# Second products four tiles behind the first ones instead of two, and a power as the pause between indirect transfers

### What does this kernel compute?

```python
x = x + 0.5 * _L0_ffn_ref(_layernorm(x), gate_w, gate_b, w1, b1, w2, b2, ln_g, ln_b)   # gelu mixture
x = x + _L0_attn_ref(_layernorm(x), ...)                                             # state-space layer
x = x + 0.5 * _L0_ffn_ref(_layernorm(x), ...)                                        # gelu mixture
x = x + 0.5 * _L1_ffn_ref(_layernorm(x), wg, w1, w3, w2)                             # swiglu mixture
x = x + _L1_attn_ref(_layernorm(x), ...)                                             # receptance layer
x = x + 0.5 * _L1_ffn_ref(_layernorm(x), ...)                                        # swiglu mixture
...
# gelu mixture, one expert: D = 128, F = 512
h = jax.nn.gelu(jnp.einsum('bsd,edf->bsef', x, w1) + b1, approximate=False)
expert_out = jnp.einsum('bsef,efd->bsed', h, w2) + b2
# swiglu mixture, one expert: H = 128, I = 256
h1 = jnp.einsum('th,eih->tei', x, w1)
h3 = jnp.einsum('th,eih->tei', x, w3)
y = jnp.einsum('tei,ehi->teh', jax.nn.silu(h1) * h3, w2)
```

### What does the change do?

`LAG` goes from 2 to 4, which is also the number of tiles in an iteration and of slots in `hid`: the second products of a tile are made right after the first products of the tile that has the same place in the next iteration. Outputs and stores follow two tiles later, and the last iteration ends with four second products. The second iteration of each stage is written out alone, outside the loop. The pause of GpSimd becomes a power instead of an addition, on the same 128x4 numbers.

```diff
-    LAG, RING = 2, 4
+    LAG, RING = 4, 4
...
-    assert ITERS * BODY == NTILES and E ** DIGITS <= 2 ** 24 and 2 * SET == BODY and LAG <= SET and LAG + BODY <= DIGITS
+    assert ITERS * BODY == NTILES and E ** DIGITS <= 2 ** 24 and 2 * SET == BODY and LAG == BODY == RING and LAG + BODY <= DIGITS
...
-                alone = [0, ITERS - 1, *ITER0[1:-1]]
+                alone = [0, ITERS - 1, *ITER0[1:-1], *(i0 + 1 for i0 in ITER0[:-1])]
...
                     first_products(s, j, i)
                     if not (first and j < LAG):
-                        second_products(s - LAG, (j - LAG) % BODY, expert_of(j), now if j >= LAG else was)
+                        second_products(s - LAG, j, expert_of(j), was)
...
                 if last:
                     for d in range(LAG):
-                        second_products(NTILES - LAG + d, BODY - LAG + d, expert_of(BODY + d), now)
+                        second_products(NTILES - LAG + d, d, expert_of(BODY + d), now)
...
-                    if (j - LAG) % SET == 0:
-                        k = (j - LAG) // SET - 1
-                        if not (first and k < 0):
+                    if j % SET == 0:
+                        k = j // SET - 3
+                        if not isinstance(i, int):
                             store(i * 2 + k, k % 2, kinds.index(was))
+                        elif i * 2 + k >= 0:
+                            store(i * 2 + k, k % 2, stage_of_iter((i * 2 + k) // 2))
...
-            for k in range(NTILES // SET - LAG, NTILES // SET):
+            for k in range(NTILES // SET - 3, NTILES // SET):
                 store(k, k % 2, len(kinds) - 1)
...
-                    if j % SET == SET - 1 and not (first and j < LAG):
-                        output(i * 2 + j // SET - 1, (j // SET + 1) % 2, i if j >= LAG else i - 1,
-                               experts[u * BODY + j - SET + 1:u * BODY + j + 1], now if j >= LAG else was)
+                    if j % SET == SET - 1 and not first:
+                        output((i - 1) * 2 + j // SET, j // SET, i - 1, experts[u * BODY + j - SET + 1:u * BODY + j + 1], was)
...
                 if last:
-                    output(NTILES // SET - 1, 1, ITERS - 1, experts[BODY:BODY + SET], now)
+                    for half in range(2):
+                        output(NTILES // SET - 2 + half, half, ITERS - 1, experts[BODY + half * SET:BODY + (half + 1) * SET], now)
...
-                rests.step(pool.tensor_tensor(pause[:, :], res["ones"][:, 0:SUB], res["neg_half"][:, 0:SUB], ALU.add))
+                rests.step(pool.tensor_tensor(pause[:, :], res["ones"][:, 0:SUB], res["neg_half"][:, 0:SUB], ALU.pow))
                 rests.settle()
```

### Where does the old version spend its time?

How to read it: one execution, slowest core, us unless ns; L and a number is a source line. 1 busy time by engine, 2 the same in 40 slices (tenths; PEclk the granted TensorE clock), 3 DMA queues, 4 the chain that set the end, 5 groups by cost and what they waited for, 6 DMA issues and landing times. The chain is left out here.

```text
span 1338.4 us, 28236 instructions
## 1 busy us (share of the span) xinstructions
PE 1016.6 (76%) x6835; PEld 851.4 (64%) x6836; DVE 768.0 (57%) x2839; ACT 559.3 (42%) x1653; POOL 754.6 (56%) x802
## 2 busy tenths in 40 slices
PE   2599988716757699997879586299879974599992
PEld 2599988713347699997768486134343434588882
DVE  4533335458685244664658344579968977465542
ACT  0356665537514366763333133252255131233441
POOL 2657483641026556776767675365626643776555
PEclk9899999958868799997989799599989986799996
DMA  8958786500004476764677486000000000578884
GB/s 228 297 184 262 235 267 211 170 20 0 0 12 169 160 227 232 232 221 146 216 223 229 139 274 195 14 0 0 1 0 0 0 0 17 189 259 264 269 270 135
DMA packets 198792, 199.71 MB, mean 149 GB/s; under 512 B 22212, under 2 KB 140310, under 8 KB 198678
## 3 DMA queue, kind: packets, MB, share of 16 engines
q1 hardware_dynamic: 123138, 136.22, 29.9%
q0 software_dynamic: 16384, 33.59, 8.8%
q10 hardware_dynamic: 59156, 28.57, 7.6%
HBM read 52.44 MB, written 49.02 MB: 76 GB/s over the span
## 5 line engine op out<-in xcount | busy, mean ns | idle before, releaser
L611 PE MATMUL gelu_hb<-gelu_xsT,gelu_weights 128*128 128x128 f32 x2208 | 307.2, 285 | 7.3 <-issue 6.9
L611 PEld LDWEIGHTS gelu_hb<-gelu_xsT,gelu_weights 128*128 128x128 f32 x2208 | 282.4, 200 | 8.9 <-issue 7.8
L708 ACT ACTIVATE gelu_hid<-gelu_hb,gelu_weights 128x128 f32<-128x128 f32 x736 | 210.2, 371 | 129.9 <-PE gelu_hb L611 117.9
L1190 POOL DMA_INDIRECT slots_x<-gelu_xn,gelu_index x176 | 173.0, 983 | 109.1 <-DVE gelu_index L921 58.9
L622 PE MATMUL gelu_ob<-w,gelu_hid 128*128 x1472 | 198.8, 279 | 1.2 <-DVE gelu_ys L961 1.1
L622 PEld LDWEIGHTS gelu_ob<-w,gelu_hid 128*128 128x128 f32 x1472 | 183.8, 196 | 1.7 <-issue 1.6
L961 DVE TENSOR_TENSOR gelu_ys<-gelu_ob,bias 128x128 f32<-128x128 f32 x184 | 51.5, 290 | 211.0 <-PE gelu_ob L622 197.8
L1851 POOL TENSOR_TENSOR rwkv_tw<-rwkv_tw,rwkv_qr 128x512 f32<-128x512 f32 x64 | 79.5, 1276 | 54.0 <-DVE rwkv_tw L1810 45.0
L602 PE MATMUL gelu_turn<-ident,gelu_xs 128*128 128x128 f32 x276 | 58.7, 297 | 66.2 <-DMA gelu_xs<-slots_x 58.5
L611 PE MATMUL swiglu_hb<-swiglu_xsT,swiglu_weights 128*128 128x128 f32 x736 | 98.9, 278 | 0.9 <-ACT swiglu_xsT L701 0.7
L701 ACT COPY gelu_xsT<-gelu_turn 128x256 f32<-128x256 f32 x138 | 51.8, 375 | 108.9 <-PE gelu_turn L602 106.6
(11 more groups left out here) (375 smaller groups left out, 2000.2 us busy)
## 6 DMA issues: line engine op xcount, KB each, us to landing
gelu_weights<-w SPq DMA_DIRECT2D x184, 258.0 KB
gelu_weights<-s SPq DMA_DIRECT2D x92, 256.0 KB
swiglu_weights<-s SPq DMA_DIRECT2D x92, 256.0 KB
gelu_xs<-slots_x SPq DMA_DIRECT2D x69, 256.0 KB
slots_y<-gelu_ys ACTq DMA_DIRECT2D x138, 128.0 KB
swiglu_xs<-slots_x SPq DMA_DIRECT2D x23, 256.0 KB
slots_y<-swiglu_ys ACTq DMA_DIRECT2D x46, 128.0 KB
slots_x<-zeros SPq DMA_DIRECT2D x2, 1984.0 KB, 13.1
```

What stands on the lines that cost most here:

```text
L611: last = pe.matmul(hb[j][:, c * P:(c + 1) * P], weights[:, j, c * P:(c + 1) * P], xsT[j // SET][:, j % SET, :], start=True, stop=True)
L708: last = act.activation(hid[:, j % RING, c * P:(c + 1) * P], hb[j][:, c * P:(c + 1) * P], ACT.Gelu, bias=weights[:, j, FF + c:FF + c + 1])
L1190: pool.indirect_dma_start(slots_x[:, :], bass.IndirectOffsetOnAxis(index[p][:, k, g:g + 1], 0), tokens[p][:, g, :], None).then_inc(sent[p] ...
```

### How fast was the old version?

| | |
|---|---|
| time before, median of 3 runs | 1336.69 us (1336.36 to 1338.41) |
| the profiled execution's own time | 1340.15 us |
| its span in the profile | 1338.4 us |
| TensorE matmul busy | 1016.6 us (76%) |
| VectorE (DVE) busy | 768.0 us (57%) |
| GpSimd (POOL) busy | 754.6 us (56%) |
| ScalarE (ACT) busy | 559.3 us (42%) |
| mean granted TensorE clock | 0.893 |

### Faster or slower?

Run time went up by 5.3%.

The kernel with the change takes 1407.37 us (median of nine runs, 1405.13 to 1411.55) against 1336.72 us for the kernel before beside it: a ratio of 1.0528, 95% interval 1.0503 to 1.0552, or about 70 us more. The profiled execution spans 1405.2 us against 1338.4. The forecast of 1368 us had the direction and half of the size.

The account below looks back on a forecast made before the run. The prediction took TensorE as nearly always busy in the gelu stages, with token loads just ahead of it. Its terms, 25 + 8 + 5 - 6 = 32 us more, gave 1368 us, between 1338 and 1394.

Parts of the forecast that it names:

- the pauses: GpSimd's 81 pauses, 67 us longer, mostly off the path; later sends that TensorE awaits around gelu stages cost 8 us.
- The gelu's wait: Gelu stages: ScalarE waits 1.06 us per tile for second products, delaying fills and loads; TensorE loses 25 us in all.
- The later stores: Stores come two tiles later, and with them GpSimd's fetches ahead of later sends: 5 us.
- The gain: The longer lag takes away TensorE's waits for hid, 6.3 us, counted as 6 us saved.

### Why the forecast had the direction and half of the size

**Main cause.** The change cost 5.3% (1336.7 to 1407.4 us, 70 us), and the longer lag and the longer pauses have about equal shares in it. With the addition put back as the pause and the lag kept, the kernel took 1366.4 us (29 us more than before); with the power alone and the old lag it took 1365.5 us (31 us more by the ratio). Some 10 us come only when both are there, so that on top of the other the power costs 41 us and the lag 39. The forecast had charged the lag with 24 us in all, near enough, and the power with 8: the pauses are where it went wrong. The 81 pauses grew from 0.21 to 1.05 us each, 68 us in all, on a GpSimd whose sends TensorE waits for and whose last fetches end each mixture. Of the 40 us that the power adds to the profile of the kernel with the longer lag, 25 are in the two stretches with swiglu stages and 17 in the two with gelu stages (a stretch between them was 2 us shorter).

**The gelu's wait: the mechanism was right, the size too large.** The forecast said that with four slots and a lag of four the gelu must wait for the second products right behind its first products, so that weights and tokens are loaded later, at 25 us. It happens in the steady gelu iterations: with the whole change the trace names the second products 154 times as what released the gelu, and with the lag alone an iteration of the first gelu stage took 8.66 us instead of 8.14. With the second products moved ahead of the first ones the iteration was back at 8.20 us and the kernel 10.5 us faster (15.5 us in the gelu stretches of the profiles). The step that was off is the wait per iteration: 0.85 us was assumed, as if the loads had nearly no slack; 0.5 us came about. The swap also lets the second products themselves, and with them the outputs, begin earlier by a tile's first products, so not all of the 10.5 us need be the gelu's wait.

**The later stores: forecast 5 us, up to 20 measured.** The kernel with the lag alone and the second products ahead of the first ones, whose gelu doesn't wait, still took 1.49% more than before, 20 us. GpSimd's waits for stored results were 77.9 us there against 54.7 before, and TensorE's waits behind two of the mixtures and the stretch from the last silu to the end together 9.4 us longer. The forecast charged only fetches ahead of sends, and not that each mixture ends with fetches that can't begin until the last stores are in. That all of the 20 us is this was not shown by a run of its own. That the forecast's sum for the lag, 25 + 5 - 6 = 24 us, came so near to the measured 29 is partly luck: the gelu's wait was too large in it and the later stores too small.

**The pauses: forecast 8 us, measured 31 alone and 41 with the lag.** This is the step that failed. The forecast put 67 us of longer pauses "on GpSimd, most of it off the path", gave no row for it, and let 8 us through, some ten pauses of the 81; what spoke for it was a busy share of 56% over the whole kernel. But in the double mixture, where TensorE waits for tokens, GpSimd has no time to spare: before and in the swiglu stage it was busy 16.0 to 16.7 of 20 us (600 to 620, 660 to 680, 740 to 760 us of the kernel before), and the rest were gaps of about 0.3 us or less between its instructions. In the last of these stretches TensorE's matmuls were busy 6.4 of 20 us; the transposes that ended its stop there at 756 us waited 13.6 us for tokens that GpSimd had sent. With the power alone the swiglu stage of the double mixture was 11.8 us longer.

**Two terms that were added do not add.** Alone, the lag cost 2.16% and the power 2.32%, together they cost 5.28%. GpSimd waits for stored results before it fetches, and longer pauses are free as long as they end inside that wait. With the power alone these waits shrank from 54.7 to 26.8 us and hid 28 us of it; on top of the lag they shrank only from 89.3 to 76.9. With the second products ahead of the first ones, so that the gelu's wait is out of it, the power again cost 3.0% on top of the lag: the two do not meet in the gelu's wait. A part of the meeting was seen at the beginning of the first mixture: with the longer lag TensorE makes no second products in the first iteration and comes to the next tokens sooner, but with the power it waits there for GpSimd's sends, and before GpSimd had fetched any stored result the power had cost 4.2 us with the lag against 1.5 without. Whether the rest comes over the later stores stays open.

**The gain was small, as forecast.** The longer lag was to take away 6 us of waits. The second products' waits for `hid` in the double mixture fell from 6.3 to 0.7 us; the first products there now wait 3.4 us for the same DVE, and the second products of the last mixture 4.3 us where they waited 1.2.

### What carries over to other kernels?

With as many slots as tiles of lag, the writer of a slot waits for the reader that has been put just before it, and everything that the writer releases comes later. Putting the reader's work ahead in the tile took that wait away here without another slot (iterations of 8.20 us instead of 8.66); more slots were not tried. An engine's busy share over the whole kernel doesn't say whether a delay on it is free; look at the stretches where the main engine stands still, and at what the delayed engine does there. Two delays that act on the same waits don't add up as two prices: run each alone and both together, and say of a share whether it is alone or on top of the other.

### What was not expected of the hardware?

A power of four numbers in each partition, 1046 ns, takes GpSimd almost as long as an addition on 512 (1279 ns in the profile of before). Its time grows with the width, by 0.15 to 0.16 us a column; these are the groups of twelve and of eight columns in the profile of before (busy us, mean ns):

```profile
L1158 POOL TENSOR_TENSOR gelu_rstd<-gelu_ve,neg_half 128x12 f32<-128x12 f32 x4 | 9.2, 2289 | 14.4 <-DVE gelu_ve L826 14.4
...
L1158 POOL TENSOR_TENSOR gelu_rstd<-gelu_ve,neg_half 128x8 f32<-128x8 f32 x4 | 6.6, 1654 | 4.9 <-DVE gelu_ve L826 4.8
```

The addition on four took 214 ns. The longer pauses did not make the indirect transfers themselves shorter: a send took 983 ns before and 980 after.
